# Two-layer graph attention kernel: GpSimd's power ahead of the second reduction of a batch, the first batch's second maxima moved into its first chunk, new places of small operations, and another order in layer 0's tail

## The diff under test

In layer 0's tail, VectorE, ScalarE and GpSimd do the same operations in another order. In layer 1, GpSimd takes the power of the chunk before ahead of the reduction of the second half's maxima, in the first chunk of a batch. The first batch's second-half maxima were made partly ahead of its first step (11 of 16); now all 16 stand in its first chunk, one a step. The places of the preparation, the maxima and the chunk's closing move by a few steps. `EARLY` = 3 makes TensorE do banks 2 and 3 of a chunk's last three steps ahead of banks 0 and 1 of those steps.

```diff
@@ layer 0
 # GpSimd
             def tail(b):
                 sum_segment(b, SEGS - 1, 0)
-                add_segment(b, SEGS - LAG - 1)
                 sum_segment(b, SEGS - 1, 1)
+                for q in range(SEGS - LAG - 1, SEGS):
+                    add_segment(b, q)
                 inverse_deviation(b, NC - 2, 1)
-                for q in range(SEGS - LAG, SEGS):
-                    add_segment(b, q)
...
 # ScalarE
             def tail(b):
+                for q in range(SEGS - LAG, SEGS):
+                    invert(b, q)
                 for t in range(T):
                     norm(b, NC - 2, t, 1)
-                for q in range(SEGS - LAG, SEGS):
-                    invert(b, q)
...
 # VectorE
                 times_gamma(b, c - 1, 1)
-                for half in range(2):
-                    add_x(b, c - 1, half)
+                add_x(b, c - 1, 0)
+                normalise(b, SEGS - LAG)
+                add_x(b, c - 1, 1)
                 for t in range(T):
                     stats(b, c - 1, t)
+                normalise(b, SEGS - 1)
+                variance(b, c - 1, 1)
                 add_bo(b, c, 0)
                 add_bo(b, c, 1)
-                variance(b, c - 1, 1)
+                for t in range(TO):
+                    add_projection(b, c, t, LAST + t)
                 add_beta(b, c, 0)
                 add_beta(b, c, 1)
-                for q in range(SEGS - LAG, SEGS):
-                    normalise(b, q)
-                for t in range(TO):
-                    add_projection(b, c, t, LAST + t)
@@ layer 1
-    EARLY = 1
-    INV_AT, ELU_AT, RES_AT, STATS_AT, OFFSET_AT = 2, 5, 7, 8, 10
-    SQUARE_AT = 8
+    EARLY = 3
+    INV_AT, ELU_AT, RES_AT, STATS_AT, OFFSET_AT = 3, 6, 6, 8, 12
+    SQUARE_AT = 7
     SCALE_AT, EXP_AT, NORM_AT = 3, 3, 12
-    MAX_AT = (9, 42)
-    ROWS_AT = (51, 15)
+    MAX_AT = (11, 43)
+    ROWS_AT = (51, 20)
...
-    uses_at = [1 + 29 * u // USES for u in range(USES)]
+    uses_at = [1 + 26 * u // USES for u in range(USES)]
...
-    max_at = {(0, j): MAX_AT[0] + 28 * j // JB for j in range(JB)}
-    max_at.update({(1, j): MAX_AT[1] + 32 * j // JB for j in range(JB)})
-    AT_START = sum(max_at[1, j] < STEPS for j in range(JB))
+    max_at = {(0, j): MAX_AT[0] + 25 * j // JB for j in range(JB)}
+    max_at.update({(1, j): MAX_AT[1] + 37 * j // JB for j in range(JB)})
+    by_chunk_1 = [j for j in range(JB) if max_at[1, j] < STEPS + JB]
+
+    def maxima(b, n, more, prev):
+        later = [(following(b), half, j) for (half, j), at in max_at.items() if at == n and more]
+        if not prev:
+            return [(b, 1, j) for i, j in enumerate(by_chunk_1) if i * JB // len(by_chunk_1) == n] + later
...
 # GpSimd
                 for c in chunks:
-                    if c == 0:
-                        reduce(b, 1)
                     if c == NC - 1 and more:
                         reduce(following(b), 0)
                     if prev:
                         inverse_deviation(*chunk_before(b, c))
+                    if c == 0:
+                        reduce(b, 1)
...
 # VectorE, prologue
-                for j in range(AT_START):
-                    dve.wait_ge(s_diag, JB)
-                    dve.wait_ge(s_mask, NC * 4)
-                    maximum((0, 0), 1, j)
+                dve.wait_ge(s_diag, JB)
```

More of the change, by code:

```diff
@@ L979, in cols_taken @@
         return 2 + prep.index(("x", g, KB - 1)) + 1
-    max_at = {(0, j): MAX_AT[0] + 28 * j // JB for j in range(JB)}
-    max_at.update({(1, j): MAX_AT[1] + 32 * j // JB for j in range(JB)})
-    AT_START = sum(max_at[1, j] < STEPS for j in range(JB))
-    def maxima(b, n, more):
+    max_at = {(0, j): MAX_AT[0] + 25 * j // JB for j in range(JB)}
[5 more added lines that the diff above has]
+            return [(b, 1, j) for i, j in enumerate(by_chunk_1) if i * JB // len(by_chunk_1) == n] + later
         due = [(b, half, j) for (half, j), at in max_at.items() if at == n + STEPS]
-        return due + [(following(b), half, j) for (half, j), at in max_at.items() if at == n and more]
+        return due + later
     def count(b, per, n=0):
@@ L1572, in steps @@
                             offset(*before)
-                        for due in maxima(b, n, more):
+                        for due in maxima(b, n, more, prev):
                             maximum(*due)
```

## The computation

```python
def _layernorm(x, axis=-1, eps=1e-5):
    m = jnp.mean(x, axis=axis, keepdims=True)
    v = jnp.var(x, axis=axis, keepdims=True)
    return (x - m) / jnp.sqrt(v + eps)

def _L1_gnn_ref(h, adj, W, a):
    Wh = jnp.einsum('bnf,fo->bno', h, W)
    s_i, s_j = Wh @ a[:Fout, 0], Wh @ a[Fout:, 0]
    e = leaky_relu(s_i[:, :, None] + s_j[:, None, :], negative_slope=0.2)
    mask = (adj > 0) | jnp.eye(N, dtype=bool)
    attention = softmax(jnp.where(mask[None], e, -jnp.inf), axis=-1)
    return elu(jnp.einsum('bij,bjo->bio', attention, Wh))

x = _layernorm(x + _L0_gnn_ref(x, adj, ...))
x = _layernorm(x + _L1_gnn_ref(x, adj, W, a))
```

## Baseline

| | |
|---|---|
| median of 3 runs | 3909.18 us |
| lowest and highest | 3906.64, 3912.08 us |
| profiled execution: time, span | 3909.21 us, 3907.5 us |
| granted TensorE clock, mean | 0.968 of full |
| PE busy | 3568.7 us (91%) |
| DVE busy | 3098.6 us (79%) |
| ACT busy | 2546.7 us (65%) |
| POOL busy | 2066.1 us (53%) |

### Its profile

How to read it: one execution, slowest core, us unless ns; L and a number is a source line. 1 busy time by engine, 2 the same in 40 slices (tenths; PEclk the granted TensorE clock), 3 DMA queues, 4 the chain that set the end, 5 groups by cost and what they waited for, 6 DMA issues and landing times. The chain is left out here.

```text
span 3907.5 us, 136362 instructions
## 1 busy us (share of the span) xinstructions
PE 3568.7 (91%) x57300; PEld 2484.9 (64%) x57300; DVE 3098.6 (79%) x3587; ACT 2546.7 (65%) x3746; POOL 2066.1 (53%) x1086
## 2 busy tenths in 40 slices
PE   6999999999999999999999999962889889889888
PEld 2656656656655665665565566531778778778767
DVE  6786887788688688788878868864989789789886
ACT  3666666666666666666666666642778778778777
POOL 1786777677687678777767867861011011011010
PEclk9999999999999999999999999986999899999999
DMA  6010010010001001001000000006112112112111
GB/s 220 3 35 19 14 35 19 14 41 14 19 14 41 14 14 41 14 19 36 19 14 20 35 14 19 19 12 237 44 55 65 55 44 76 55 44 76 44 48 40
DMA packets 137032, 162.43 MB, mean 42 GB/s; under 512 B 30032, under 2 KB 113872, under 8 KB 134352
## 3 DMA queue, kind: packets, MB, share of 16 engines
q1 hardware_dynamic: 135152, 152.91, 11.9%
q10 hardware_dynamic: 1248, 0.40, 0.1%
HBM read 119.48 MB, written 33.75 MB: 39 GB/s over the span
## 5 line engine op out<-in xcount | busy, mean ns | idle before, releaser
L277 POOL TENSOR_TENSOR psums<-probs 128x1024 f32<-128x1024 f32 x512 | 1288.5, 2517 | 625.4 <-ACT probs L381 620.6
L381 ACT ACTIVATE probs<-probs 128x1024 f32<-128x1024 f32 x1024 | 1083.6, 1058 | 813.4 <-DVE probs L857 791.9
L493 PE MATMUL ctx_ps<-probs,v_rows 64*32 64x512 f32 x16256 | 1482.8, 590 | 11.7 <-DVE seg_ctx L780 10.3
L857 DVE SCALAR_TENSOR_TENSOR probs<-sc_ps,clip_hi 128x1024 f32<-128x1024 f32 x1024 | 1225.1, 1216 | 219.5 <-PE sc_ps L480 208.4
L480 PE MATMUL sc_ps<-q_cols,k_cols 64*32 64x512 f32 x16384 | 1212.0, 591 | 47.7 <-DVE probs L857 44.3
L1412 PE MATMUL out_ps<-wh,e 128*128 128x257 f32 x4096 | 942.6, 387 | 114.6 <-DVE e L1549 110.9
L1412 PEld LDWEIGHTS out_ps<-wh,e 128*128 128x128 f32 x4096 | 782.9, 193 | 240.9 <-issue 74.2
L493 PEld LDWEIGHTS ctx_ps<-probs,v_rows 64*32 64x32 f32 x16256 | 662.6, 106 | 289.5 <-issue 189.0
L480 PEld LDWEIGHTS sc_ps<-q_cols,k_cols 64*32 64x32 f32 x16384 | 533.9, 106 | 341.9 <-issue 217.6
L487 PE MATMUL den_ps<-psums,ones 64*32 64x512 f32 x4064 | 600.0, 591 | 17.4 <-DVE seg_ctx L780 10.6
L288 POOL TENSOR_TENSOR ctx_t<-ctx_t,seg_ctx 128x1024 f32<-128x1024 f32 x224 | 536.7, 2396 | 56.6 <-DVE seg_ctx L780 56.6
(11 more groups left out here) (89 smaller groups left out, 3199.3 us busy)
## 6 DMA issues: line engine op xcount, KB each, us to landing
x_cols<-in_xT SPq DMA_DIRECT2D x8, 2048.0 KB, 7.8
probs<-in_adjT SPq DMA_DIRECT2D x16, 1024.0 KB, 8.3
x_rows<-in_x SPq DMA_DIRECT2D x32, 512.0 KB, 4.1
x<-res SPq DMA_DIRECT2D x32, 512.0 KB, 2.9
x_in<-x SPq DMA_DIRECT2D x32, 512.0 KB, 5.6
e<-in_adjT SPq DMA_DIRECT2D x16, 1024.0 KB, 11.4
x_res<-x SPq DMA_DIRECT2D x32, 512.0 KB, 4.8
out<-h SPq DMA_DIRECT2D x32, 512.0 KB, 3.2
```

Of the source, the lines that this page charges most:

```text
L277: pool.tensor_tensor(psums[:, q % 2, pair, :], probs[:, (SJ * q) % RING, pair, :], probs[:, (SJ * q + 1) % RING, pair, :], ALU.add).then_i ...
L381: act.activation(probs[:, n % RING, pair, :], probs[:, n % RING, pair, :], ACT.Exp, scale=DH ** -0.5).then_inc(s_exp, 1)
L493: return pe.matmul(ctx_ps[quad(h), z, :], v_rows[head_rows(r), n % JB, at:at + QUAD], probs[head_rows(r), n % RING, h, :], start=start, st ...
L857: dve.scalar_tensor_tensor(out=probs[:, n % RING, pair, :], in0=sc_ps[:, p, :, :], scalar=-LIM, in1=clip_hi[:, j, c * CW:(c + 1) * CW][:, ...
```

## A guess before measuring

The prediction took TensorE as nearly full in layer 1 apart from one stall per batch, with VectorE the next limit; 77 us (seven batch starts) + 9 (first batch's maxima) + 3 (layer 0's tail) = 89 us, so 3820 us, range 3800 to 3848.

## On the chip

Change in run time: -3.2%.

The kernel after takes 3781.59 us (median of 4 runs, 3779.32 to 3786.61) against 3907.91 us before (3905.16 to 3912.08). The ratio is 0.9678, with a 95% interval from 0.9661 to 0.9694. The change makes the kernel 126.3 us faster; 89 us were forecast.

A forecast was written before the change was run, and what follows sets the result against it.

The follow-up runs named there:

- the swap alone: The kernel before with only GpSimd's power put ahead of the second half's reduction in a batch's first chunk, all places unchanged: 3817.06 us, ratio 0.9762.

## Looking back

### What to carry to other kernels

When an engine waits in the middle of a stretch in which it is otherwise full, its own wait is the measure of the loss (14.86 us here), not the shorter idle time of the engine behind it (10.55 us), which lives on buffered work for a while and here then paid with a lower clock. In an in-order queue, put the short operation that others wait for ahead of the long one that waits for late data; then ask at once who wants the long one's result, and move that place too, with an eye on the last batch, where the waiting engine has less to do and gets there sooner. Work that is moved from a prologue into a chunk gains nothing where the same engine is the limit of the chunk.

### What the runs showed of the hardware

Where GpSimd and VectorE worked at once, both could take longer. The reduction at a batch's start took 3.24 us in all seven of the kernel before, while VectorE stood still. With the power put ahead of it and nothing else changed, it took 5.33 to 6.39 us in the first six starts, beside a working VectorE, and 3.24 us in the last, where VectorE stood waiting again. One of them:

```profile
3445.09 6.39 POOL L1235 PARTITION_ALL_REDUCE highest<-best  x1 [5.94 <-issue]
```

In each of these six a maximum of VectorE that began during the reduction took 2.92 us in place of 1.28 us. The reductions of the first halves, which ran beside VectorE in the kernel before too, took 3.49 to 4.02 us there, each with one such slow maximum; so not every reduction beside a working VectorE takes 5 to 6 us.

The power took 1.01 to 1.05 us where no operation of VectorE was running when it began, even if a maximum followed 0.07 us later, and 1.91 to 4.29 us where one was, in the kernel before, with the swap alone and in the kernel after. Over all of layer 1 its mean rose from 2.24 us to 3.45 us with the whole change. Spans on GpSimd are rough in the profile, but these repeat from batch to batch. So taking the stall away made the reduction 2 to 3 us longer, which helps to explain why its result missed step 15. The Trainium skill says in "GPSIMD Engine Reference", section "Specifications", that GpSimd shares its SBUF interfaces with VectorE, with contention when VectorE's instruction has two SBUF inputs; the maxima, the larger sides and the masking have two each, and the 3.24 us against 5.33 to 6.39 us agree. No run here separated the kinds of VectorE's instructions.

Each reduction also begins about 6 us late after the small operation ahead of it (88.3 us in 15 reductions of the kernel before), and a power right behind a reduction began 6.85 us late. Where a power has time before its data are there, as in the kernel after, no such gap was seen (0.24 us after `var_eps`). The trace also has an instruction of GpSimd's own queue for the power's line; in the kernel after:

```profile
L1243 POOLq MODIFY_POOL_CONFIG  x30: 98/98/98, 2771.3 to 3683.8; - x30
```

The last of these stands at 3683.8 us, where the last reduction ends, 10.5 us ahead of the power, which then waits for `var_eps`. In the kernel before the last one stands at 3788.7 us, again at the end of a reduction, and the power, whose data were there, began at 3795.67 us. That this instruction brings the gap, and that the gap then passes while the engine waits for data anyway, fits both kernels but was not tested.
